# Scan stage: each bank's y product behind that bank's x*B products instead of all four behind the last bank

## The chip, the cores and the metric

The kernel runs on one core of a Trainium2 chip. The metric is the device time of one execution in microseconds; the runs shown are given by their median. The profile is of one execution, and its trace holds every instruction with its start and duration.

## What is computed

The reference is a chain of four blocks on 4096 tokens of 256 channels: a state-space layer, a routed feed-forward layer with eight experts, causal attention in latent form, and a gated feed-forward layer with sixteen experts, each added to its input and layer-normalised. The change lies in the first one, whose core is a recurrence over 2048 time steps (every other token):

```python
def step(h, xt):                       # h: 256 x 64, xt: 256
    h = jnp.tanh(h * A + xt[:, :, None] * Bm)
    y = h @ c_sum + Dv * xt            # c_sum: 64
    return (h, y)
h_last, ys = jax.lax.scan(step, h0, x_proj)
```

## The kernel before

The recurrence is cut into 16 chunks of 128 time steps (CHUNKS, LEN) that run side by side. Each chunk starts 20 steps early (WARM) from a state of zero, so that its state has settled when its own steps begin; later a comparison counts the elements where two chunks disagree at a seam, and a step-by-step version stands by for that case. So `scan_chunks` (line 287) makes 148 steps in t. The state of one step is 128 partitions (two halves of 64 states) by 128 channels by 16 chunks, kept in a ring of three in SBUF (`hist`, printed as h_ring by the profile).

A step is cut into four banks g of 32 channels, 512 columns each, and each bank goes through the engines in this order:

- TensorE, `products` (line 347): two matmuls of 256 columns write x*B of the bank into PSUM bank 4 + g (line 356, operands of type float32r, 128 weight columns). They wait until the tanh of the same bank of the step before has read that PSUM bank (h_ready).
- GpSimd (line 385) multiplies the old state by A for banks 0 to 2, VectorE (line 392, `decay`) for bank 3.
- VectorE, `add` (line 401), adds that to the PSUM bank, in the order add 0, add 1, decay, add 2, add 3.
- ScalarE (line 457) takes the tanh and writes the new state into the ring.

From step 20 on, TensorE also makes the y of the finished step: `outputs` (line 360) is called for step t-1 behind the products of step t. It has four float32 matmuls (line 367), one for each bank, over 512 columns, each with 32 weight columns. Bank g's result goes to PSUM partitions 32g to 32g+31 of one of two collecting banks, in which 16 steps add up. The trace shows each of these matmuls as two records, so 128 steps give 1024 records. `y_step` counts the finished steps of y. It is read by ScalarE (line 449), which may write a ring slot again only when the y of the step three back is done, and by VectorE (`turn_y`, line 403), which turns a collecting bank every 16 steps; `take_y` (line 409) then adds Dv*x into `xpT`. SyncE loads the next rows of x (line 283) as the products are counted.

Each engine runs its own queue in program order, and all of the order between engines is by semaphores. TensorE's queue for the scan is written out by the loop at lines 372 to 376:

```python
for t in range(STEPS + 1):
    if t < STEPS:
        products(t)
    if t - 1 >= WARM:
        outputs(t - 1)
```

Within `products` the wait before bank g is for G*(t-1)+g+1 tanh operations, and `outputs` waits once, for all four banks of its step.

Of the kernel before, what the change touches and what calls it, by code (L numbers as in the profile page):

```python
# [23 lines left out]
CHUNKS = 16  # L24
LEN = TP // CHUNKS
WARM = 20
XW = WARM + TP + LEN
BX = 4
BY = 16
JR, RR = 16, 8  # L30
# [256 lines left out]
def scan_chunks(nc, k, a):  # L287
# [5 lines left out]
    STEPS = WARM + LEN  # L293
    NBX = STEPS // BX
    NBY = LEN // BY
    G = 4
    GD = P // G
# [3 lines left out]
    with ExitStack() as ctx:  # L301
# [6 lines left out]
        xb_ready, pool_ha, dve_ha, u_ready, h_ready, y_step, y_turned, y_taken, warm_kept = (  # L308
            sem("ch_" + n) for n in ("xb", "pool_ha", "dve_ha", "u", "h", "y_step", "y_turned", "y_taken", "warm"))
        compared, counted, summed, told = (sem("ch_" + n) for n in ("compared", "counted", "summed", "told"))  # L310
        k.x_in = [sem(f"po_x_in{g}") for g in range(NG_LN)]
        ps = k.psum
# [7 lines left out]
        def state(t, d0, d1):  # L320
            return hist[:, t % RING, d0:d1, :]

        @block.sync
        def _(sp):
            loaded = 0
            for blk in range(2, NBX):
                for i, (b0, b1) in enumerate(X_RUNS):
                    if b0 == blk and i:
                        sp.wait_ge(k.rows_saved[i], 32)
                sp.wait_ge(xb_ready, G * BX * (blk - 1))  # L330
                load_x_rows(sp, k, a, blk)
                if blk >= 12 and loaded < NG_LN:
                    for i in range(1, len(X_RUNS)):
                        if loaded == 0:
                            sp.wait_ge(k.rows_saved[i], 32)
                    rows = slice(loaded * LNG // 2, (loaded + 1) * LNG // 2)
                    sp.dma_start(k.stream[:, :, :].rearrange("p (i j) c -> p i (j c)", j=2)[:, rows, :],
                                 a["x"].rearrange("(i p j) c -> p i (j c)", p=P, j=2)[:, rows, :]).then_inc(k.x_in[loaded], 16)
                    if loaded == 0:
                        sp.wait_ge(k.zeros_ready, 1)  # L340
                    sp.dma_start(a["inbox"][loaded * 1024:(loaded + 1) * 1024, :].rearrange("(s p) c -> p s c", p=P),
                                 k.zeros[:, :].unsqueeze(1).to_broadcast([P, 8, D])).then_inc(k.inbox_zeroed, 16)
                    loaded += 1

        @block.tensor
        def _(pe):
            def products(t):
                blk, tl = t // BX, t % BX
                if tl == 0:
                    pe.wait_ge(k.rows_in[blk % 2], 16 * JR * (blk // 2 + 1))  # L350
                for g in range(G):
                    if t:
                        pe.wait_ge(h_ready, G * (t - 1) + g + 1)
                    for m in (2 * g, 2 * g + 1):
                        half = (m % 2) * JR * CHUNKS
                        last = pe.matmul(ps[:, 4 + g, half:half + JR * CHUNKS], k.Bw[:, m, :],  # L356
                                         k.X[:, blk % 2, m, :, tl * CHUNKS:(tl + 1) * CHUNKS], start=True, stop=True)
                    last.then_inc(xb_ready, 1)

            def outputs(t):  # L360
                n = t - WARM
                by, tl = n // BY, n % BY
                if tl == 0 and by >= 2:
                    pe.wait_ge(y_turned, by - 1)
                pe.wait_ge(h_ready, G * (t + 1))
                for g in range(G):
                    last = pe.matmul(ps[GD * g:GD * (g + 1), 1 + by % 2, :], k.Wy[:, tl, :],
                                     state(t, GD * g, GD * (g + 1)).rearrange("p d c -> p (d c)"), start=(tl == 0), stop=(tl == BY - 1))
                last.then_inc(y_step, 1)

            pe.wait_ge(k.b_in, 16 * JR)
            for t in range(STEPS + 1):
                if t < STEPS:
                    products(t)
                if t - 1 >= WARM:
                    outputs(t - 1)
            pe.wait_ge(counted, 1)
            pe.matmul(ps[:, 4, 0:1], k.ones[:, :], count[:, :], start=True, stop=True).then_inc(summed, 1)

# [1977 lines left out]
```

## Time and profile before

| what | value |
|---|---|
| time, median of 3 runs | 3644.38 us (3641.85 to 3654.29) |
| the profiled execution | 3648.04 us |
| its span | 3646.5 us |
| mean granted clock of TensorE | 0.917 of full |
| instructions | 65770 |
| TensorE busy over the span | 87% |
| VectorE busy over the span | 74% |

Times in the profile are microseconds from the start of the span, unless they are marked ns. PE is TensorE's matmuls, PEld its weight loads, DVE is VectorE, ACT is ScalarE, POOL is GpSimd. The scan runs from about 79 to 548 us. PEclk is the share of TensorE's full clock that was granted. An operation's duration is that of its record; matmul records overlap, since the next one starts while the one before is still on its way out, so the time from start to start says more of their cost than the length of one. In a timeline, operations of one kind that follow each other are merged into one row with their count (x8), and the second number is the time from the first start to the last end.

### The profile page before, as it was taken

The page shows a single profiled execution, that of the slowest core. Times are in us where ns is not written, and L with a number is a line of the kernel's source. Part 1 is how long each engine was busy: PE and PEld are TensorE (multiplying, and loading weights), DVE is VectorE, ACT ScalarE, POOL GpSimd, SP SyncE. Part 2 cuts the span into 40 slices and gives each one's busy share as a digit, 9 for nine tenths or more (in the row PEclk, how much of TensorE's full clock was granted, in tenths as well). Part 3 has the DMA queues.
Part 4 walks back from the last instruction along what each step waited for, and adds up shares of the span by engine and source line. Part 5 has one row for each costly group of instructions (what it writes and reads, how often), then busy time and mean ns, then how long its engine had stood idle before and what let it go on. Part 6 is the DMA issues. An engine that isn't in the chain of part 4 may idle for free. (4 is left out here: it accounts for less than half of the span.)

```text
span 3646.5 us, 65770 instructions
## 1 busy us (share of the span) xinstructions
PE 3175.2 (87%) x24499; PEld 1952.6 (54%) x24499; DVE 2714.3 (74%) x4135; ACT 2051.6 (56%) x3846; POOL 1007.3 (28%) x1025
## 2 busy tenths in 40 slices
PE   5888887089995769999999999999999857999997
PEld 2544435068885644344444444444444335888886
DVE  5999996133343656888888888888998056888888
ACT  3777772054453323478788888888888712333333
POOL 2999992722123610001111111111111210000000
PEclk7699997599997875789999999999999978999999
DMA  5132001322222553002121212121200000000001
GB/s 178 23 95 86 21 18 40 143 96 81 75 75 88 183 135 42 5 15 40 23 40 23 40 25 38 25 39 24 39 14 12 19 9 18 9 13 13 9 13 46
DMA packets 139440, 176.02 MB, mean 48 GB/s; under 512 B 59567, under 2 KB 106947, under 8 KB 137200
## 3 DMA queue, kind: packets, MB, share of 16 engines
q1 hardware_dynamic: 118832, 128.91, 14.4%
q0 software_dynamic: 19584, 42.14, 3.7%
q10 hardware_dynamic: 768, 1.57, 0.4%
q8 instruction: 157, 2.57, 0.3%
q14 instruction: 99, 0.81, 0.1%
HBM read 103.05 MB, written 69.73 MB: 47 GB/s over the span
## 5 line engine op out<-in xcount | busy, mean ns | idle before, releaser
L1845 DVE TENSOR_REDUCE row_max<-psum 128x2 f32<-128x1024 f32 (+2 forms) x1152 | 1272.0, 1134 | 193.0 <-PE psum L1719 132.4
L1798 ACT ACTIVATE probs_T<-psum 128x512 f32<-128x512 f32 (+3 forms) x2304 | 1155.4, 562 | 332.0 <-PE psum L1743 182.8
L1763 PE MATMUL psum<-probs_T,v_all 128*17 128x256 f32 (+1 forms) x8704 | 695.0, 387 | 0.6 <-issue 0.6
L1719 PE MATMUL psum<-k_rows,q_rows 48*128 48x512 f32 (+3 forms) x2304 | 653.5, 472 | 38.3 <-DVE row_max L1845 20.9
L1743 PE MATMUL psum<-q_rows,k_rows 50*128 50x512 f32 (+3 forms) x2304 | 679.4, 435 | 2.7 <-DMA q_rows<-max_parts 2.7
L385 POOL TENSOR_TENSOR h_times_a<-h_ring,a_turned 128x512 f32<-128x512 f32 x441 | 452.4, 1069 | 74.4 <-ACT h_ring L457 74.4
L1743 PEld LDWEIGHTS psum<-q_rows,k_rows 50*128 50x128 f32 x2304 | 331.5, 191 | 251.9 <-ACT probs_T L1798 207.4
L457 ACT ACTIVATE h_ring<-psum 128x512 f32<-128x512 f32 x592 | 351.8, 598 | 132.3 <-DVE psum L401 105.4
L2093 PE MATMUL psum<-x_T,w_part 128*128 128x512 f32 x1632 | 403.3, 396 | 23.7 <-POOL w_part L2153 23.7
L1719 PEld LDWEIGHTS psum<-k_rows,q_rows 48*128 48x128 f32 x2304 | 280.1, 195 | 261.8 <-issue 167.2
L401 DVE TENSOR_TENSOR psum<-psum,h_times_a 128x512 f32<-128x512 f32 x588 | 375.2, 692 | 21.7 <-POOL h_times_a L385 21.3
L356 PE MATMUL psum<-x_spread,b_spread 128*128 128x256 f32 x1184 | 284.5, 350 | 81.4 <-ACT h_ring L457 51.1
L2093 PEld LDWEIGHTS psum<-x_T,w_part 128*128 128x128 f32 x1632 | 300.3, 190 | 84.0 <-POOL w_part L2153 23.8
L1763 PEld LDWEIGHTS psum<-probs_T,v_all 128*17 128x17 f32 x8704 | 169.1, 96 | 308.1 <-ACT probs_T L1798 161.2
L1688 POOL DMA_DIRECT2D o_raw<-o_acc x64 | 37.0, 578 | 1069.6 <-ACT o_acc L1810 1021.7
L356 PEld LDWEIGHTS psum<-x_spread,b_spread 128*128 128x128 f32 x1184 | 187.7, 207 | 258.8 <-ACT h_ring L457 207.4
L2192 DVE SCALAR_TENSOR_TENSOR stream<-psum,comb,stream 128x256 f32<-128x256 f32 x544 | 236.5, 477 | 0.6 <-PE psum L2105 0.6
L2105 PE MATMUL psum<-w_part,hidden_T 128*128 128x256 f32 x1632 | 218.2, 284 | 15.5 <-DVE hidden_T L2178 15.5
L2105 PEld LDWEIGHTS psum<-w_part,hidden_T 128*128 128x128 f32 x1632 | 213.4, 192 | 29.8 <-DVE hidden_T L2178 16.9
L911 PE MATMUL psum<-xeT_part,w_part 128*128 128x512 f32 x768 | 180.4, 394 | 25.8 <-ACT hT_part L952 13.1
L2129 ACT ACTIVATE hidden_T<-hidden_f 128x512 fp32r<-128x512 f32 x136 | 86.0, 632 | 204.4 <-DVE hidden_f L2173 204.4
L2153 POOL TENSOR_TENSOR w_part<-attn_T,w_part 128x768 fp32r<-128x768 f32 x17 | 31.4, 1850 | 600.1 <-ACT w_part L2117 492.9
(226 smaller groups left out, 3432.8 us busy)
## 6 DMA issues: line engine op xcount, KB each, us to landing
w_raw<-in_w SPq DMA_DIRECT2D x16, 1024.0 KB
qk_rows<-qk_split SPq DMA_DIRECT2D x64, 256.0 KB, 3.3
q_rows<-qk_rows SPq DMA_DIRECT2D x42, 256.0 KB, 12.1
k_rows<-qk_rows SPq DMA_DIRECT2D x42, 256.0 KB, 17.1
x_spread<-x_rows SPq DMA_DIRECT2D x592, 16.0 KB
inbox<-zeros SPq DMA_DIRECT2D x8, 1024.0 KB, 6.8
xe_sb<-inbox SPq DMA_DIRECT2D x8, 1024.0 KB, 5.9
outbox<-ye_sb POOLq DMA_DIRECT2D x8, 1024.0 KB, 10.3
```

The costliest lines, as they stand in the source:

```text
L356: last = pe.matmul(ps[:, 4 + g, half:half + JR * CHUNKS], k.Bw[:, m, :], k.X[:, blk % 2, m, :, tl * CHUNKS:(tl + 1) * CHUNKS], start=True, ...
L385: pool.tensor_tensor(ha[:, d0:d1, :], state(t - 1, d0, d1), k.A2[:, d0:d1].unsqueeze(2).to_broadcast([P, d1 - d0, CHUNKS]), ALU.mult).then ...
L401: dve.tensor_tensor(u(g), u(g), ha[:, GD * g:GD * (g + 1), :], ALU.add).then_inc(u_ready, 1)
L457: act.activation(state(t, GD * g, GD * (g + 1)), u(g), ACT.Tanh).then_inc(h_ready, 1)
L1719: last = pe.matmul(ps[:, bank_of_S(s, j), 0:width], q[at, b, i * P:(i + 1) * P], kk[at, b, mm * CH:mm * CH + width], start=True, stop=not ...
L1743: last = pe.matmul(ps[:, bank, o:CH], kk[at, b, kt * P:(kt + 1) * P], q[at, b, qc * CH + o:(qc + 1) * CH], start=True, stop=not diag)
L1763: last = pe.matmul(ps[at:at + HD + 1, 7, lo:HALF], k.v[:, kt, 2 * (n // 4) + j, :], pt[:, u % RING_P, j, HALF * half + lo:HALF * (half + 1 ...
L1798: act.activation(pt[:, u % RING_P, j, o:CH], ps[:, S_BANKS + at_item % RING_ST, o:CH], ACT.Exp, scale=SCALE).then_inc(taken, 1)
L1845: dve.tensor_reduce(mx[:, n % 4, heads[0]:heads[-1] + 1, QT * c + i % QT, mm], ps[:, banks, 0:width], AX.X, ALU.max).then_inc(maxed, 1)
L2093: last = pe.matmul(ps[:, 2 * half + c % 2, :], w_part[:, b, wp, at:at + INTER], xT[:, xp, h, c * CH:(c + 1) * CH], start=(n == 0 and h == ...
L2105: last = pe.matmul(ps[:, 4 + 2 * (c % 2) + s // 2, (s % 2) * D:(s % 2 + 1) * D], hT[:, c % 2, hp, s * P:(s + 1) * P], w_part[:, b, wp, WCO ...
L2192: last = dve.scalar_tensor_tensor(k.stream[:, n, :], ps[:, 4 + 2 * (c % 2) + s // 2, (s % 2) * D:(s % 2 + 1) * D], k.comb[:, bass.ds(e, 1) ...
```

## The change

`products` and `outputs` take the bank g as an argument, and the loop runs over the banks outside both. For each bank TensorE is now given the two x*B products of step t and then the y product of step t-1. The wait of `outputs` is for its own bank alone. The increment of `y_step` stays on the product of bank 3, and the wait for `y_turned` stays ahead of bank 0. The number and shape of the matmuls are the same.

```diff
--- before.py
+++ after.py
@@ -344,36 +344,36 @@
 
         @block.tensor
         def _(pe):
-            def products(t):
+            def products(t, g):
                 blk, tl = t // BX, t % BX
-                if tl == 0:
+                if tl == 0 and g == 0:
                     pe.wait_ge(k.rows_in[blk % 2], 16 * JR * (blk // 2 + 1))
-                for g in range(G):
-                    if t:
-                        pe.wait_ge(h_ready, G * (t - 1) + g + 1)
-                    for m in (2 * g, 2 * g + 1):
-                        half = (m % 2) * JR * CHUNKS
-                        last = pe.matmul(ps[:, 4 + g, half:half + JR * CHUNKS], k.Bw[:, m, :],
-                                         k.X[:, blk % 2, m, :, tl * CHUNKS:(tl + 1) * CHUNKS], start=True, stop=True)
-                    last.then_inc(xb_ready, 1)
-
-            def outputs(t):
+                if t:
+                    pe.wait_ge(h_ready, G * (t - 1) + g + 1)
+                for m in (2 * g, 2 * g + 1):
+                    half = (m % 2) * JR * CHUNKS
+                    last = pe.matmul(ps[:, 4 + g, half:half + JR * CHUNKS], k.Bw[:, m, :],
+                                     k.X[:, blk % 2, m, :, tl * CHUNKS:(tl + 1) * CHUNKS], start=True, stop=True)
+                last.then_inc(xb_ready, 1)
+
+            def outputs(t, g):
                 n = t - WARM
                 by, tl = n // BY, n % BY
-                if tl == 0 and by >= 2:
+                if tl == 0 and by >= 2 and g == 0:
                     pe.wait_ge(y_turned, by - 1)
-                pe.wait_ge(h_ready, G * (t + 1))
-                for g in range(G):
-                    last = pe.matmul(ps[GD * g:GD * (g + 1), 1 + by % 2, :], k.Wy[:, tl, :],
-                                     state(t, GD * g, GD * (g + 1)).rearrange("p d c -> p (d c)"), start=(tl == 0), stop=(tl == BY - 1))
-                last.then_inc(y_step, 1)
+                pe.wait_ge(h_ready, G * t + g + 1)
+                last = pe.matmul(ps[GD * g:GD * (g + 1), 1 + by % 2, :], k.Wy[:, tl, :],
+                                 state(t, GD * g, GD * (g + 1)).rearrange("p d c -> p (d c)"), start=(tl == 0), stop=(tl == BY - 1))
+                if g == G - 1:
+                    last.then_inc(y_step, 1)
 
             pe.wait_ge(k.b_in, 16 * JR)
             for t in range(STEPS + 1):
-                if t < STEPS:
-                    products(t)
-                if t - 1 >= WARM:
-                    outputs(t - 1)
+                for g in range(G):
+                    if t < STEPS:
+                        products(t, g)
+                    if t - 1 >= WARM:
+                        outputs(t - 1, g)
             pe.wait_ge(counted, 1)
             pe.matmul(ps[:, 4, 0:1], k.ones[:, :], count[:, :], start=True, stop=True).then_inc(summed, 1)
```

## Rows read from the trace of the kernel before

**Rows 1.** Page: busy us of each engine, share of span, instructions.

```profile
PE 3175.2 (87%) x24499; PEld 1952.6 (54%) x24499; DVE 2714.3 (74%) x4135; ACT 2051.6 (56%) x3846; POOL 1007.3 (28%) x1025
```

**Rows 2.** Windows, two stretches: busy per engine, PEclk, DMA share, GB/s.

```profile
120.00:150.00 30.00, 26.41 (x94) 18.00 (x92) 29.09 (x49) 23.64 (x43) 29.05 (x30) 0.56 0.09 19
...
200.00:300.00 100.00, 86.58 (x507) 40.98 (x508) 100.00 (x164) 74.92 (x126) 97.17 (x95) 1.00 0.43 126
```

**Rows 3.** Groups by line, 60-560 us: busy, mean ns | idle before.

```profile
L385 POOL TENSOR_TENSOR h_times_a<-h_ring,a_turned 128x512 f32<-128x512 f32 x441 | 452.4, 1069 | 74.4 <-ACT h_ring L457 74.4
L401 DVE TENSOR_TENSOR psum<-psum,h_times_a 128x512 f32<-128x512 f32 x588 | 375.2, 692 | 21.7 <-POOL h_times_a L385 21.3 <-PE psum L356 0.4
L457 ACT ACTIVATE h_ring<-psum 128x512 f32<-128x512 f32 x592 | 351.8, 598 | 132.3 <-DVE psum L401 105.4 <-PE psum L356 19.2
L356 PE MATMUL psum<-x_spread,b_spread 128*128 128x256 f32 x1184 | 284.5, 350 | 81.4 <-ACT h_ring L457 51.1 <-PEq L67 19.1
...
L367 PE MATMUL psum<-h_ring,y_weights 128*32 128x512 f32 x1024 | 137.1, 608 | 1.5 <-ACT h_ring L457 1.5
L392 DVE TENSOR_TENSOR h_times_a<-h_ring,psum 128x512 f32<-128x512 f32 x147 | 99.5, 677 | 0.0
...
L413 DVE SCALAR_TENSOR_TENSOR xpT<-xpT,Dv_sb,y_turned 128x256 f32<-128x256 f32 x16 | 12.5, 786 | 0.0
```

**Rows 4.** Waits, 79 to 545 us: total us, times, longest.

```profile
PEld psum L356 <- ACT h_ring L457: 207.4, 396, 1.5
...
DVE psum L401 <- POOL h_times_a L385: 21.3, 5, 20.2
```

**Rows 5.** Timeline of one step: start, us, engine, line, operation [idle <-releaser].

```profile
161.30 2.55 DVE L401 TENSOR_TENSOR psum<-psum,h_times_a 128x512 f32<-128x512 f32 x4
...
161.66 0.75 PE L356 MATMUL psum<-x_spread,b_spread 128*128 128x256 f32 x4
162.03 2.46 ACT L457 ACTIVATE h_ring<-psum 128x512 f32<-128x512 f32 x4 [0.60 <-DVE psum L401]
...
162.68 1.11 PE L356 MATMUL psum<-x_spread,b_spread 128*128 128x256 f32 x4 [0.28 <-ACT h_ring L457]
163.28 0.30 PEld L356 LDWEIGHTS psum<-x_spread,b_spread 128*128 128x128 f32 x2 [0.30 <-ACT h_ring L457]
...
163.72 1.06 PE L367 MATMUL psum<-h_ring,y_weights 128*32 128x512 f32 x8
...
164.71 0.53 PEld L356 LDWEIGHTS psum<-x_spread,b_spread 128*128 128x128 f32 x4 [0.84 <-issue]
164.71 0.75 PE L356 MATMUL psum<-x_spread,b_spread 128*128 128x256 f32 x4
```

**Rows 6.** Timeline of PE, four narrow looks inside that step.

```profile
162.68 0.51 PE L356 MATMUL psum<-x_spread,b_spread 128*128 128x256 f32 x2 [0.28 <-ACT h_ring L457]
...
163.72 0.62 PE L367 MATMUL psum<-h_ring,y_weights 128*32 128x512 f32 x2
...
163.72 0.64 PE L367 MATMUL psum<-h_ring,y_weights 128*32 128x512 f32 x4
...
164.17 0.61 PE L367 MATMUL psum<-h_ring,y_weights 128*32 128x512 f32 x4
```

**Rows 7.** Timeline of PE, full-width float32 products of 512 columns, line 214.

```profile
28.89 3.70 PE L214 MATMUL psum<-xsT,w_in_sb 128*128 128x512 f32 x8 [0.94 <-DVE xsT L173]
```

**Rows 8.** Timeline of PE, the first and the last two y bursts.

```profile
145.09 1.79 PE L367 MATMUL psum<-h_ring,y_weights 128*32 128x512 f32 x8
...
146.81 1.38 PE L356 MATMUL psum<-x_spread,b_spread 128*128 128x256 f32 x8
...
543.67 1.06 PE L367 MATMUL psum<-h_ring,y_weights 128*32 128x512 f32 x8
...
546.28 1.07 PE L367 MATMUL psum<-h_ring,y_weights 128*32 128x512 f32 x8 [1.55 <-ACT h_ring L457]
```

**Rows 9.** Line 401, 150-540 us: count: ns min/median/max, first, last start.

```profile
L401 DVE TENSOR_TENSOR psum<-psum,h_times_a x494: 670/691/700, 149.8 to 539.4; 128x512 f32<-128x512 f32 x165
```

## The prediction

> **What bounds the kernel now.** I read the page's busy shares first [rows 1]. Over the whole span PE leads with 87%, which says little: the change touches only the scan, some 400 of 3646 us, so I went to the sums of busy time over stretches of that stage [rows 2]. There the picture is another one. From 200 to 300 us VectorE is busy for 100.00 of 100 us, GpSimd for 97, PE for 86, ScalarE for 75, and PE's clock is granted in full (1.00, the 2.4 GHz level). The groups by line [rows 3] and the table of waits [rows 4] agree: line 401's adds are idle 21.7 us in the whole scan, and a single wait of 20.2 us makes up nearly all of it. PE is the one that waits: its weight loads of line 356 sat 207.4 us for ScalarE.
>
> One step of the scan [rows 5] shows the cadence. A y burst starts at 163.72; the products of the next step start at 164.71, those of this step started at 161.66, so a step takes 3.05 us. VectorE's five operations of a step (four adds, one decay, about 0.61 us apart) fill it. PE does its work in three pieces: four x*B products (banks 0 and 1), four more (banks 2 and 3, a pair behind each tanh), then eight y records. Over many steps the y bursts run from 145.09 to 543.67 us [rows 8], 126 intervals, so the mean step is 398.58 / 126 = 3.16 us; the 0.1 us over 3.05 is VectorE's turning and taking of y, line 413 in [rows 3] being part of it. So the bound is VectorE, with GpSimd just behind, and PE has some slack: it idles 0.28 us before its second piece [rows 5], waiting for a tanh, and is 86% busy.
>
> **The change, part by part.** The diff removes no product and adds none. It moves each y product from the end of the step to right behind its bank's pair of x*B products. The wait that it carries asks for the same count of h_ready as that pair's own wait (bank g of step t-1), so it is satisfied whenever PE gets there: no new waiting, price zero. Nothing of SP's or GpSimd's queues moves. The increment of y_step stays on the last of the four products, and its readers (the ring's reuse in ScalarE three steps later, the turning of y) have whole steps to spare: zero too.
>
> What is not free is the place. Today the four y products write four different strips of 32 PSUM partitions and use four different column strips of the array, and nothing stands between them. The narrow looks at one burst [rows 6] show what this gives: two records started at 163.72 span 0.62 us, four span 0.64, so the four starts lie 0.02 us apart in all; the second pass of all four begins at 164.17, and the whole burst of eight spans 1.06 us where one record alone is about 0.6. They run side by side. A float32 product with 512 columns is two passes, and a pass takes 0.45 us from start to start. Is that 0.45 the price of four sharing the array, so that one alone is quicker? The full-width float32 products of line 214, also 512 columns, say no: eight in a row span 3.70 us [rows 7], (3.70 - 0.59) / 7 = 0.44 us each, one at a time. A pass over 512 float32 columns costs 0.43 to 0.45 us whether it fills 128 columns of the array or 32. After the change an x*B pair that needs the whole array stands between any two y products, so they can no longer run side by side, and each pays both its passes alone.
>
> The price of a slot, from the same step. A lone y product: first pass at 163.72, x*B at 164.71, 0.99 us for the four staggered ones, less the stagger of 0.02: **0.97 us**. A pair of x*B products ahead of a y: weight load at 163.28, y at 163.72 [rows 5]: **0.44 us**. Both include the change from full width to strips and back. Four of each: 4 x (0.97 + 0.44) = **5.64 us** a step for PE.
>
> The Trainium skill, in "TensorEngine Tiling (Array Packing)", section "Key Properties", says that a change of tiling mode, not merely of the tile, drains the TensorE. This speaks against the change, which goes from two such changes in a step to eight. The trace fits in part, as the next x*B starts 0.54 us after a last pass whose record is 0.59 long; the rule taken in full is the drain rival below.
>
> Does anything else become late? With PE at 5.64 us a step, bank 3's pair starts at 3 x 1.41 = 4.23, ends 0.51 later [rows 6], its add takes 0.69 [rows 9] and its tanh 0.60 [rows 3]: done at 6.03 us, 0.4 us into the next step, while PE wants it at 4.23 us into that step. The other banks have as much room. GpSimd's three operations (3.2 us) and VectorE's five (3.05) now fit in the shadow of PE, and so do the turning and taking of y, so the mean step is 5.64, with nothing on top. PE alone is the bound.
>
> The sum. 127 steps carry y products between x*B products (steps 21 to 147; the last burst, of step 147, has none left to stand between and runs as before). 126 of them lengthen by 5.64 - 3.16 = 2.48 us: 312.5 us. In the last one only the way to bank 3's tanh counts. Now it ends when the last burst starts, at 546.28; that step began 2.06 us ahead of the burst at 543.67 (as 161.66 is ahead of 163.72), at 541.61, so it takes 4.67 us; then 6.03: +1.4. The first steps fall before the clock rises: the burst at 145.09 took 1.72 us to the next product at 146.81 [rows 8], against 0.99 later, and until then some 4 us of the first such step run at the lower clock (0.56 of full on average from 120 to 150 us against 1.00 later [rows 2], so mostly the 1.2 GHz level); I put 1.5 us on it, an estimate from these two gaps: 0.73 more for a y, and two y in that time. Together **+315 us**. The profiled execution was 3648.0 us (span 3646.5 us), so 3963; the median of the runs is 3.7 us lower than that execution, so **3960 us**, 1.087 times the time before.
>
> **The rivals.**
>
> *Weight loads slip under the y product.* The x*B pair costs 0.44 because its first weight load is exposed. If it ran while y streams, the pair would cost 0.33 (products inside a run of four are 0.12 us apart: 0.51 to the end of the second [rows 6], 0.75 for four [rows 5]). 4 x (0.33 + 0.97) = 5.20, 2.04 x 126 + 3 = +260: **3904 us**. Against it: at 164.71 the weight load starts together with its product, although bank 0's tanh, begun at 162.03, takes 0.60 [rows 3] and so had ended at 162.63; it could have gone ahead under the burst and did not [rows 5]. The Trainium skill, "TensorE: Matmul & The Clock Gate", section "The mechanism", lets a weight load be pulled ahead of products in flight when its row group is another or it goes to the background weight buffer; by the second of these this rival would hold, and that is why it has a chance at all against the row.
>
> *Full drain at every change.* Each piece waits for the record before it to end: y 0.45 + 0.59 = 1.04, the pair 0.51, 4 x 1.55 = 6.20, 3.04 x 126 + 3 = +386: **4030 us**. This is also what the drain rule named above would give if the records' modelled ends are the true ones. Against it: today's burst starts 0.44 after a pair whose span is 0.51, so it doesn't wait for that end.
>
> *Nothing is lost at a change.* Streaming alone: two passes of 0.43 and two products of 0.12, 4 x 1.10 = 4.40, +159: **3803 us**. No piece of the present trace comes that tight across a change.
>
> *A lone y is quicker than a burst.* If the four strips share one feed, a lone pass could go at the x*B products' rate, 0.12 us per 256 columns, 0.24 a pass: y 0.57, 4 x 1.01 = 4.04, +111: **3756 us**. Line 214 speaks against it.
>
> *Faster, the other side.* Bank 0's products stand 0.84 us behind the burst today. With the burst gone, and if PE keeps up, VectorE's adds may meet fewer PE writes in PSUM: from their median of 0.691 to their shortest, 0.670 us [rows 9], 4 x 0.021 x 127 = 11 us, **3634 us**; with PE keeping up and no such gain the time is **unchanged, 3644 us**. It decides at 4 x (0.44 + y) = 3.05, y = 0.32 us: a y product would have to cost less than one of its two passes does now. The same case covers a chip that still ran the y products of different strips side by side across the products between them.
>
> **How the numbers follow.** PE-bound at about 5.64 us a step: 0.62, own range 3930 to 3990 (a few hundredths either way in each of four slots). Weight loads hidden: 0.13. Full drain: 0.12. Nothing lost: 0.05. Lone y quicker: 0.04. Faster by the adds: 0.02. Unchanged: 0.02. The predicted time is the first case's, 3960. The range takes in the first three, 3895 to 4035, which is 0.87 of the chance and leaves out the far ones. A measurement of this kernel can tell about 0.3% (11 us) from no change. Faster by more than that 0.02, within it 0.02, slower 0.96.
>
> **What would show it right or wrong.** In the timeline of one step the eight y records should fall apart into four twos, each about 1.04 us long with 0.45 between its passes and an x*B pair between one and the next; a step from bank 0 to bank 0 should be near 5.64 us. The adds of line 401 should show about 2.5 us of idle per step, most of it put down to line 356, and GpSimd should fall from 97% to near 57% of the stretch; PE's busy share should rise above 95%. The steps up to 20, and all behind the scan, should be as before. A slot of 1.3 us instead of 1.41 means that weight loads were hidden; 1.55 means a drain; steps still at 3.16 us would mean that the y products still overlap, and the reasoning falls.

## The result and the profile after

The changed kernel takes 3953.98 us (median of 3 runs, 3938.04 to 3955.28) against 3644.38 us: ratio 1.0836, interval 1.0786 to 1.0886. It is slower by 310 us. The forecast was 3960 us, range 3895 to 4035. The profiled execution was 3938.04 us, the fastest of the three, with a span of 3936.3 us.

The page of the changed kernel, busy us by engine, answers to [rows 1]:

```profile
PE 3516.8 (89%) x24499; PEld 1997.5 (51%) x24499; DVE 2754.4 (70%) x4135; ACT 2052.1 (52%) x3846; POOL 1018.8 (26%) x1025
```

PE has 341.6 us more of busy records with the same number of instructions. VectorE has 40.1 us more and GpSimd 11.5; theirs is the same work in records that overlap less, as the groups by line below show. The windows of the scan (columns as in [rows 2]):

```profile
120.00:150.00 30.00, 26.72 (x75) 16.47 (x75) 26.72 (x44) 22.12 (x40) 27.95 (x28) 0.56 0.09 19
200.00:300.00 100.00, 100.00 (x284) 30.70 (x282) 61.79 (x92) 42.21 (x71) 55.96 (x53) 1.00 0.11 28
```

Up to 150 us little differs, since y begins at 143.12 us here and at 145.09 before. From 200 to 300 us PE is now busy for the whole 100 us, and VectorE has fallen from 100.00 to 61.79, GpSimd from 97.17 to 55.96. The bound has changed engines. The groups by line of the scan, which answer to [rows 3] (line 355 was 356, line 365 was 367):

```profile
L365 PE MATMUL psum<-h_ring,y_weights 128*32 128x512 f32 x1024 | 533.4, 606 | 0.4 <-ACT h_ring L457 0.4
L385 POOL TENSOR_TENSOR h_times_a<-h_ring,a_turned 128x512 f32<-128x512 f32 x441 | 464.1, 1057 | 375.8 <-ACT h_ring L457 375.8
L401 DVE TENSOR_TENSOR psum<-psum,h_times_a 128x512 f32<-128x512 f32 x588 | 406.2, 698 | 297.1 <-PE psum L355 257.9 <-POOL h_times_a L385 21.0
...
L355 PE MATMUL psum<-x_spread,b_spread 128*128 128x256 f32 x1184 | 313.5, 358 | 27.8 <-PEq L67 19.2 <-ACT h_ring L457 8.4
```

The y records of line 365 cover 533.4 us, against 137.1 before, while the length of one is the same (606 ns, 608 before): they no longer lie on top of each other. Line 401's adds idle 297.1 us, before 21.7. The table of waits from 79 to 860 us names what they wait for ([rows 4] for before):

```profile
PEld psum L355 <- issue: 340.3, 386, 20.0
DVE psum L401 <- PE psum L355: 257.2, 359, 1.4
...
DVE psum L401 <- POOL h_times_a L385: 21.0, 3, 20.4
```

The wait for GpSimd is the old one at the start; the wait of VectorE for line 355's products was 0.4 us before and is 257.2 now. The first line is about PE's own weight loads: in nearly all of its 386 cases the load of an x*B pair stood for 0.84 us with its tanh long done, which means that it did not start under the y product ahead of it (the rows at 202.17 below show one case). One step in the timeline of the changed kernel ([rows 5] for before; PE's rows and one of its weight loads):

```profile
200.76 0.51 PE L355 MATMUL psum<-x_spread,b_spread 128*128 128x256 f32 x2
...
201.20 1.04 PE L365 MATMUL psum<-h_ring,y_weights 128*32 128x512 f32 x2
...
202.17 0.30 PEld L355 LDWEIGHTS psum<-x_spread,b_spread 128*128 128x128 f32 x2 [0.84 <-issue]
202.18 0.51 PE L355 MATMUL psum<-x_spread,b_spread 128*128 128x256 f32 x2
...
202.61 1.05 PE L365 MATMUL psum<-h_ring,y_weights 128*32 128x512 f32 x2
...
203.59 0.51 PE L355 MATMUL psum<-x_spread,b_spread 128*128 128x256 f32 x2
...
206.41 0.51 PE L355 MATMUL psum<-x_spread,b_spread 128*128 128x256 f32 x2
```

This shows the whole change: x*B pair, two y records, x*B pair, two y records, and so on without a gap, from 200.76 to 206.41 us, which is 5.65 us for four slots of 1.41. Bank 3's y ends behind bank 3's pair as it did, but the other three now have a place each. The first steps with y, and the comparison that ends the scan (it started at 546.27 us before):

```profile
143.12 1.92 PE L365 MATMUL psum<-h_ring,y_weights 128*32 128x512 f32 x2
...
144.97 0.80 PE L355 MATMUL psum<-x_spread,b_spread 128*128 128x256 f32 x2
...
145.69 1.39 PE L365 MATMUL psum<-h_ring,y_weights 128*32 128x512 f32 x2
...
147.01 0.51 PE L355 MATMUL psum<-x_spread,b_spread 128*128 128x256 f32 x2
...
147.45 1.04 PE L365 MATMUL psum<-h_ring,y_weights 128*32 128x512 f32 x2
...
863.08 2.16 DVE L434 TENSOR_TENSOR h_times_a<-warm_end,h_ring 128x1920 f32<-128x1920 f32 x1 [0.66 <-ACT h_ring L457]
```

The first two slots with y, at the lower clock for the most part, take 1.85 + 0.72 and 1.32 + 0.44 us, against 1.41 later. The comparison starts 863.08 - 546.27 = 316.8 us later. So the scan lost 316.8 us, while the measured total lost 309.6 us in the medians and 290.0 us between the two profiled executions. The 27 us by which the last figure is smaller came back in one later stage, which the change doesn't touch. Its windows, from the attention's first score product to the first product of the last stage, in the changed kernel:

```profile
1650.00:3331.50 1681.50, 1568.58 (x15664) 731.89 (x15664) 1358.07 (x1576) 1197.18 (x2438) 247.60 (x353) 0.94 0.16 27
1650.00:1967.50 317.50, 292.75 (x2563) 131.59 (x2563) 276.03 (x276) 184.33 (x373) 19.48 (x29) 0.83 0.25 34
```

and in the kernel before:

```profile
1332.50:3041.50 1709.00, 1598.72 (x15664) 741.89 (x15664) 1359.09 (x1576) 1198.03 (x2438) 247.59 (x353) 0.92 0.16 27
1332.50:1650.00 317.50, 294.05 (x2269) 128.75 (x2271) 250.55 (x253) 161.57 (x328) 12.38 (x19) 0.72 0.20 28
```

1681.5 against 1709.0 us, with a granted clock of 0.94 in the place of 0.92; most of the difference is in the first 317.5 us (0.83 against 0.72). The instructions are the same, and the kernel before alone ranges from 3624.85 to 3664.16 us in 13 executions measured beside the experiments. Over the 13 traces of this case the stage takes 1681.5 to 1712.5 us, and the granted clock of its first 317.5 us goes from 0.83 to 0.72. The longest is the run with the waits alone (1712.5 us), and the run with the burst in the middle takes 1685.4, though both have the instructions of the kernel before behind the scan. The two profiled executions compared here happen to lie near opposite ends of that range. The stage is shorter where more of it is granted the 2.4 GHz level. What sets the level there wasn't tried. For the experiments below I therefore go by the start of the comparison at the end of the scan, which such changes later on don't reach; its own start varies by 1 to 2 us from kernel to kernel, as the scan's first product starts between 79.1 and 80.9 us.

### The profile page after: what moved, and what is told of

It is laid out like the page before. It is cut to its first block and busy times, and to the rows that moved or that the text cites. A ratio compares the mean times of both kernels' runs of the same rounds, so it can differ in the third digit from the quotient of the medians.

```text
span 3936.3 us, 65770 instructions
## 1 busy us (share of the span) xinstructions
PE 3516.8 (89%) x24499; PEld 1997.5 (51%) x24499; DVE 2754.4 (70%) x4135; ACT 2052.1 (52%) x3846; POOL 1018.8 (26%) x1025
## 5 line engine op out<-in xcount | busy, mean ns | idle before, releaser
L1763 PE MATMUL psum<-probs_T,v_all 128*17 128x256 f32 (+1 forms) x8704 | 682.2, 381 | 2.1 <-issue 2.1
L1719 PE MATMUL psum<-k_rows,q_rows 48*128 48x512 f32 (+3 forms) x2304 | 640.8, 464 | 38.8 <-DVE row_max L1845 21.0
L1743 PE MATMUL psum<-q_rows,k_rows 50*128 50x512 f32 (+3 forms) x2304 | 668.1, 428 | 4.3 <-DMA q_rows<-max_parts 3.7
L401 DVE TENSOR_TENSOR psum<-psum,h_times_a 128x512 f32<-128x512 f32 x588 | 406.2, 698 | 297.1 <-PE psum L355 257.9
L385 POOL TENSOR_TENSOR h_times_a<-h_ring,a_turned 128x512 f32<-128x512 f32 x441 | 464.1, 1057 | 375.8 <-ACT h_ring L457 375.8
L365 PE MATMUL psum<-h_ring,y_weights 128*32 128x512 f32 x1024 | 533.4, 606 | 0.4 <-ACT h_ring L457 0.4
L355 PE MATMUL psum<-x_spread,b_spread 128*128 128x256 f32 x1184 | 313.5, 358 | 27.8 <-PEq L67 19.2
```

Source lines behind the costliest of these rows:

```text
L385: pool.tensor_tensor(ha[:, d0:d1, :], state(t - 1, d0, d1), k.A2[:, d0:d1].unsqueeze(2).to_broadcast([P, d1 - d0, CHUNKS]), ALU.mult).then ...
L401: dve.tensor_tensor(u(g), u(g), ha[:, GD * g:GD * (g + 1), :], ALU.add).then_inc(u_ready, 1)
L1719: last = pe.matmul(ps[:, bank_of_S(s, j), 0:width], q[at, b, i * P:(i + 1) * P], kk[at, b, mm * CH:mm * CH + width], start=True, stop=not ...
L1743: last = pe.matmul(ps[:, bank, o:CH], kk[at, b, kt * P:(kt + 1) * P], q[at, b, qc * CH + o:(qc + 1) * CH], start=True, stop=not diag)
L1763: last = pe.matmul(ps[at:at + HD + 1, 7, lo:HALF], k.v[:, kt, 2 * (n // 4) + j, :], pt[:, u % RING_P, j, HALF * half + lo:HALF * (half + 1 ...
```

## The experiments

My theory: a y product that stands alone costs PE its two passes of streaming and two changes of mode (from the full array to strips of 32 columns, and back), and it is the number of separate bursts in a step that counts. The rivals: each y away from the end has its price, the waits have, or the price is all in the switching. The code below is shortened to the lines that place the products; start and stop flags, the layout of the widened weights and the loop's last turn are left out. "Comparison" is the start of the comparison that ends the scan, 546.3 us in the kernel before.

**Two and two.** Banks in pairs: x*B of two banks, then their two y products.

```diff
-for g in range(G):
-    if t < STEPS: products(t, g)
-    if t - 1 >= WARM: outputs(t - 1, g)
+for pair in ((0, 1), (2, 3)):
+    for g in pair:
+        if t < STEPS: products(t, g)
+    for g in pair:
+        if t - 1 >= WARM: outputs(t - 1, g)
```

> The banks are taken two by two: x*B of banks 0 and 1, y of banks 0 and 1, x*B of 2 and 3, y of 2 and 3. All work is done. Theory (what counts is how many separate y bursts a step has, since y products of different strips that follow each other run side by side): a slot of two pairs and two y products costs PE 0.44 + 0.24 + 0.98 = 1.66 us, so 3.32 us a step against VectorE's mean of 3.16, about 0.16 to 0.25 x 126 = 20 to 32 us more than before, 3665 to 3676 us. Rival (each y product in itself has its price as soon as it is not behind the last bank, or each bank's wait costs): near the changed kernel's 5.65 us a step, over 3900 us.

Measured: 3668.69 us (8 runs), ratio 1.0073 (1.0048 to 1.0098), comparison at 569.0 us. The timeline of PE:

```profile
200.03 0.75 PE L355 MATMUL psum<-x_spread,b_spread 128*128 128x256 f32 x4
200.70 1.05 PE L365 MATMUL psum<-h_ring,y_weights 128*32 128x512 f32 x4
201.69 0.76 PE L355 MATMUL psum<-x_spread,b_spread 128*128 128x256 f32 x4
202.37 1.05 PE L365 MATMUL psum<-h_ring,y_weights 128*32 128x512 f32 x4
203.35 0.76 PE L355 MATMUL psum<-x_spread,b_spread 128*128 128x256 f32 x4
```

200.03 to 203.35 us: 3.32 us a step, as forecast. Four y records span 1.05 us, no more than two do. Two of the four y products have left the end of the step, and the price is 23 us: the step was 3.16 us by VectorE, and only what PE needs above that is paid. A rival that charges for each product moved, a third of PE's growth from 2.17 (worked out below) to 5.65 us, would put this step, with two moved, near 4.5 us, and it falls.

**The waits alone.** The loop over the banks is run twice, first with all products, then with all outputs, each with its own wait.

```diff
 for g in range(G):
     if t < STEPS: products(t, g)
+for g in range(G):
     if t - 1 >= WARM: outputs(t - 1, g)
```

> The order of before (all x*B, then all four y), with the wait for h_ready split by bank as in the change. All work is done. Theory (the waits cost nothing, the place costs everything): the step stays at 3.16 us in the mean, the stage ends where it did (comparison at about 546 us), 3644 us within 0.3%. Rival (three more semaphore waits ahead of y products break the side-by-side start of the four): the burst grows from 1.06 us towards 3.6 us and the step to 5 us or more.

Measured: 3649.74 us, ratio 1.002 (0.9998 to 1.0043), comparison at 548.1 us with the scan's first product 1.4 us later than before. The burst is as it was:

```profile
303.65 1.07 PE L365 MATMUL psum<-h_ring,y_weights 128*32 128x512 f32 x8
```

The three added waits cost nothing that can be told apart from zero. The whole price is in the place.

**Full width.** The weights of y are widened by zeros, so that each product fills the array and no strip exists.

```diff
-last = pe.matmul(ps[GD * g:GD * (g + 1), 1 + by % 2, :], k.Wy[:, tl, :],
+last = pe.matmul(ps[:, 1 + by % 2, :], k.Wy[:, tl, 96 - GD * g:96 - GD * g + P],
```

> The changed kernel's order, but each y product has 128 weight columns, of which 96 are zero, so that it writes all four strips (adding zeros to three) and the array is never split into strips. All work is done, with the same result. It tells what the changes between strips and full width cost from what the lost running side by side costs. If the change of mode costs what the gaps in the trace suggest (0.1 us at each end of a piece and 0.1 us of exposed weight load), PE needs 4 x (2 x 0.43 + 2 x 0.12) = 4.40 us a step instead of 5.65, and the comparison at the end of the scan starts near 546 + 126 x 1.24 = 703 us; total near 3800 us. If the gaps come from something else (alternating data types, the wait, the semaphore), the step stays at 5.65 us and the total at about 3950 us. In neither case does it go below 4.3 us, as nothing runs side by side.

Measured: 3788.99 us, comparison at 703.9 us (703 expected). The timeline of PE:

```profile
200.63 0.81 PE L355 MATMUL psum<-x_spread,b_spread 128*128 128x256 f32 x2
201.27 1.02 PE L365 MATMUL psum<-h_ring,y_weights 128*128 128x512 f32 x2
201.73 0.80 PE L355 MATMUL psum<-x_spread,b_spread 128*128 128x256 f32 x2
202.37 0.59 PE L365 MATMUL psum<-h_ring,y_weights 128*128 128x512 f32 x1
```

From pair to pair it is 1.10 us, 4.40 a step. So with nothing but zeros added, four times the columns of weights, the same order is 1.25 us a step faster: that is the price of the eight changes between strips and full width, 0.16 us each. It includes the weight load of each pair: here the load of the pair at 201.73 starts at 201.70, when the y's second pass (201.27 + 0.43) has just begun, while in the changed kernel it starts 0.52 us after that pass (201.65 and 202.17). How the 0.16 us divides between that load and whatever else a change costs isn't shown. (The records of the pair span 0.81 us here, 0.51 there; the starts, not the lengths, carry the cost.) What is left of the loss is the running side by side.

**One strip.** The order of before; all four y products of a step go to the same strip.

```diff
-last = pe.matmul(ps[GD * g:GD * (g + 1), 1 + by % 2, :], k.Wy[:, tl, :],
+s = tl % G
+last = pe.matmul(ps[GD * s:GD * (s + 1), 1 + by % 2, :], k.Wy[:, tl, :],
```

> The order and waits of before, with the four y products of a step all written to one and the same strip (strip t mod 4) instead of four. Left out by that: y itself is wrong (banks are mixed), so later stages work on other data; the work in the scan is the same. It takes away the running side by side and nothing else. Theory: eight y passes one after the other, 7 x 0.45 + 0.54 = 3.7 us, and the eight x*B products in a row 1.16 us, so 4.85 us a step, and the comparison at the end of the scan starts near 546 + 126 x 1.7 = 760 us. Rival (PE interleaves them anyway, or the price of the change was only the switching): the step stays at 3.16 us and the comparison at 546 us.

Measured: 3823.7 us, comparison at 744.7 us. PE:

```profile
202.12 1.25 PE L356 MATMUL psum<-x_spread,b_spread 128*128 128x256 f32 x8
203.30 3.62 PE L368 MATMUL psum<-h_ring,y_weights 128*32 128x512 f32 x8
206.85 1.24 PE L356 MATMUL psum<-x_spread,b_spread 128*128 128x256 f32 x8
```

The burst spans 3.62 us in place of 1.06, the step is 206.85 - 202.12 = 4.73 us. I had 4.85, since I took 0.45 us a pass from the staggered burst; back to back in one strip a pass costs (3.62 - 0.59) / 7 = 0.43, next to 0.44 for line 214's [rows 7]. Without any added change of mode, and in the old order, taking away the side by side alone costs 198 us of the 317.

**Full width, y last.** Both at once: full-width y in the order of before.

> Full-width y products (96 of 128 weight columns zero, all work done, same result) in the order of before: all x*B, then the four y products. The y products can't run side by side, and there are no strips. Theory: with nothing to run side by side and no change of mode, the place of the y products doesn't matter; PE needs the same 4.40 us a step as with the products interleaved, and the comparison at the end of the scan starts within some 5 us of 704. Rival (interleaving has a price of its own, by data type or by the alternation of weight loads): PE needs clearly less than 4.40 here, 3.9 us or below, and the comparison starts before 645 us.

Measured: 3803.91 us, comparison at 705.3 us, 1.4 us from the interleaved one, with a first product 0.5 us later. PE:

```profile
304.71 1.53 PE L355 MATMUL psum<-x_spread,b_spread 128*128 128x256 f32 x8
306.08 3.60 PE L365 MATMUL psum<-h_ring,y_weights 128*128 128x512 f32 x8
309.11 1.54 PE L355 MATMUL psum<-x_spread,b_spread 128*128 128x256 f32 x8
```

The step is 309.11 - 304.71 = 4.40 us, as in the interleaved order. Where there is nothing to run side by side and no mode to change, the place of the y products costs nothing that shows. Interleaving in itself is free, so the rival with a price for alternation falls. The same step gives the price of a change a second time: one strip, in this order and with two changes, takes 4.73 us, 0.33 more, which is again 0.16 a change.

**Half the columns.** The changed order, each y over 256 columns.

```diff
+cols = slice(tl // 8 * GW // 2, (tl // 8 + 1) * GW // 2)
-... ps[GD * g:GD * (g + 1), 1 + by % 2, :] ...
+... ps[GD * g:GD * (g + 1), 1 + by % 2, cols] ...
```

> The changed kernel with each y product over 256 of its 512 columns (the first half of the columns in the first 8 of 16 steps, the second half in the others). Left out: half of y, so later stages work on other data. Number of y products, waits and switches as in the changed kernel. Theory (a lone y product costs PE its two passes of streaming, plus fixed gaps): each pass is 0.21 us shorter, a slot 1.41 - 0.43 = 0.98 to 0.99, a step 3.96 us, and the comparison at the end of the scan starts near 863 - 126 x 1.70 = 649 us. Rival (the price is in latencies, waits or the drain, not in streaming): the step stays above 5 us and the comparison after 780 us.

Measured: 3745.41 us, comparison at 647.4 us (649 expected). PE:

```profile
299.91 0.51 PE L355 MATMUL psum<-x_spread,b_spread 128*128 128x256 f32 x2
300.35 0.62 PE L366 MATMUL psum<-h_ring,y_weights 128*32 128x256 f32 x2
300.89 0.51 PE L355 MATMUL psum<-x_spread,b_spread 128*128 128x256 f32 x2
```

A slot is 0.98 us, 0.43 less for two passes of 256 columns less. The cost of a lone y is streaming, column for column; the fixed part of the slot stays.

**The burst in the middle.** The whole burst, one step late, behind bank 1.

```diff
 for g in range(G):
     if t < STEPS: products(t, g)
-    if t - 1 >= WARM: outputs(t - 1, g)
+    if g == 1 and t - 2 >= WARM:
+        for b in range(G): outputs(t - 2, b)
```

> The four y products stay together, but the burst of step t-2 stands behind bank 1's x*B products of step t, in place of that of step t-1 behind bank 3's. All work is done. Theory (one unbroken burst a step costs PE 0.99 us wherever it is, and VectorE sets the step): PE needs about 3.0 us a step, VectorE 3.05; bank 2's products come up to 0.3 us later than its add could use them, or just in time: the step stays at 3.16 to 3.2 us, the comparison at the end of the scan starts between 546 and 553 us, total within 0.3% of before. Rival (it is moving y away from the end of the step that costs): a step of 3.5 us or more, the comparison after 585 us.

Measured: 3644.1 us (10 runs), ratio 0.9989 (0.9958 to 1.002), comparison at 547.5 us. An unbroken burst can stand elsewhere for nothing that shows, and nothing is won by it either.

**Thin y.** The order of before, y cut to one column in 14 of 16 steps.

> The order of before, with the y products cut to one of 512 columns in 14 of 16 steps. Left out: most of y, so later stages work on other data. It shows what the burst at the end of the step costs in the kernel before. Theory (VectorE sets the step): no gain beyond a few us, the comparison at the end of the scan starts between 538 and 546 us. Rival (the burst is on the path today, so spreading it in the right way could pay): a step of 2.9 us or less, the comparison before 520 us.

Measured: 3661.54 us, comparison at 555.3 us. Theory and rival both missed: the theory had 538 to 546, the rival less than 520. The window from 200 to 300 us, and PE in it:

```profile
200.00:300.00 100.00, 86.42 (x492) 62.78 (x496) 97.98 (x161) 73.10 (x124) 95.69 (x94) 0.56 0.40 116
```

```profile
303.29 0.24 PE L368 MATMUL psum<-h_ring,y_weights 128*32 128x1 f32 x8
303.51 1.11 PE L356 MATMUL psum<-x_spread,b_spread 128*128 128x256 f32 x4
305.30 1.39 PE L356 MATMUL psum<-x_spread,b_spread 128*128 128x256 f32 x4 [0.69 <-ACT h_ring L458]
```

The burst has shrunk to 0.24 us, but the granted clock is 0.56, mostly the 1.2 GHz level, where the kernel before had 1.00. The adds (line 402) waited 7.4 us for PE from 150 to 540 us, in eight waits of up to 1.06 us, seven of them some 52 us, or 16 steps, apart. The seven stand where bursts were left at their full 512 columns: the one at 192.83 us spans 1.94 us in place of 1.06, and the x*B products behind it come too late for the add of bank 0. With the scan's first product 0.9 us later, that makes 8.3 of the 9 us by which the scan ended later. So the thin bursts gained nothing, and the few full ones cost more at the lower clock.

**Half the columns, y last.** The same question with less taken away.

> The order of before, each y product over 256 of its 512 columns as in the half-column run of the changed order. Left out: half of y, so later stages work on other data. The run with y cut to one column lost time while its granted clock in the scan was 0.56 of full in place of 1.00; this one is to show the same cut with less taken from PE. Theory (the burst is not on the path; the late end of the thin run came from the clock): if the clock stays at 1.00 in the scan, the comparison starts within 2 us of 546; if it falls, near 555 as with the thin y. Rival (a shorter burst in itself brings a gain): with the clock at 1.00 the comparison starts before 540 us.

Measured: 3632.08 us (one run), comparison at 548.0 us. The clock:

```profile
200.00:300.00 100.00, 75.91 (x499) 43.69 (x499) 99.63 (x164) 74.67 (x127) 96.81 (x95) 0.95 0.41 120
300.00:400.00 100.00, 79.78 (x509) 46.24 (x510) 99.91 (x164) 74.75 (x126) 97.11 (x95) 0.90 0.18 50
```

PE's busy share is 76 to 80% and the granted clock 0.95 and 0.90. It lies between the two cases of the expectation, and so does not separate them cleanly: the scan's first product starts 1.4 us late and the comparison 1.7 us late, so half a burst wins nothing. VectorE is busy for 99.63 and 99.91 of 100 us in these windows, so it sets the step and there was nothing to win; that the burst is off the path in the kernel before is shown within 2 us.

**Three and one; three bursts.** The rule in the open: with one burst, PE's step is 1.18 us of x*B (202.12 to 203.30 in the one-strip run) and 0.99 of y, 2.17 us; each more should add 1.16.

```diff
-    if t - 1 >= WARM: outputs(t - 1, g)
+    if t - 1 >= WARM:
+        for b in ((), (), (0, 1, 2), (3,))[g]: outputs(t - 1, b)   # three and one
+        for b in ((0,), (1,), (), (2, 3))[g]: outputs(t - 1, b)    # three bursts
```

> Two bursts a step, split unevenly: y of banks 0, 1, 2 behind bank 2's x*B, y of bank 3 behind bank 3's. All work is done. Theory (PE's step is 2.17 us with one burst and 1.16 us more for each further burst, whatever its size): 3.33 us a step as with two and two, the comparison at the end of the scan starts near 569 to 575 us. Rival (it is the number of y products away from the end that counts, three here against two in the even split): later than 600 us.

> Three bursts a step: y of bank 0 behind bank 0, of bank 1 behind bank 1, of banks 2 and 3 behind bank 3. All work is done. By the same rule 2.17 + 2 x 1.16 = 4.49 us a step, the comparison starts near 546 + 126 x 1.33 + 1 = 715 us. A rival in which the price grows otherwise than by bursts (first split dear, others cheap, or the reverse) would miss this by 30 us or more.

Measured: 3657.92 us and comparison at 571.8 us for three and one; 3809.84 us and 716.0 us for three bursts (715 expected). PE with three bursts:

```profile
200.83 0.76 PE L355 MATMUL psum<-x_spread,b_spread 128*128 128x256 f32 x4
201.51 1.05 PE L365 MATMUL psum<-h_ring,y_weights 128*32 128x512 f32 x4
202.50 0.51 PE L355 MATMUL psum<-x_spread,b_spread 128*128 128x256 f32 x2
...
203.91 0.51 PE L355 MATMUL psum<-x_spread,b_spread 128*128 128x256 f32 x2
...
205.33 0.75 PE L355 MATMUL psum<-x_spread,b_spread 128*128 128x256 f32 x4
```

200.83 to 205.33 us is 4.50 us. So steps of 2.17 (room below VectorE's 3.05), 3.32, 4.50 and 5.65 us for one to four bursts: 1.15 to 1.18 more for each. Three and one takes 3.33 us a step (its six x*B records start at 201.26 and again at 204.59), two and two 3.32; the comparisons are 2.8 us apart.

## Why the prediction held, point by point

- *What bounds the kernel.* VectorE before, with PE's 2.17 us of need beside its 3.05: a burst of half the columns ends the scan no earlier, with VectorE as busy as before. One reading was loose: I read PE's slack off one idle stretch of 0.28 us and 86% of busy time. Its need is 0.88 us less than VectorE's 3.05; the tails of the records reach into its waits and make it look fuller.
- *No price for the waits.* Shown by the run with the waits alone.
- *The slot, 0.97 + 0.44 = 1.41 us.* Measured 1.41 in the changed kernel (202.18 to 203.59). The step, forecast at 5.64, is 5.65.
- *A pass costs the same alone.* The rival of a shared feed falls with the one-strip and the half-column runs: 0.43 us a pass of 512 columns, half of it for 256.
- *The full drain.* Each slot would be 1.55 us; it is 1.41. The full-width run puts 0.16 us on each change. The Trainium skill, "TensorEngine Tiling (Array Packing)", section "Key Properties", says that a change of tiling mode drains the engine. The trace agrees in so far as each change has a price, of 0.16 us, and not with a wait for the modelled end of the record, which would make the slot 1.55.
- *Weight loads under y.* A y's successor still starts its weight load with its product (202.17 and 202.18). In the full-width run the first weight load of a pair is out of the way, and the pair and y cost 1.10. So here the loads hid where the mode stayed, and in no row shown across a change of mode.
- *The sum.* 126 x 2.48, the last step and the slow first steps: 315 us forecast, 316.8 measured at the comparison. The first steps cost what was put on them: from the first y at 143.12 to the third at 147.45 it is 4.33 us, where two slots are 2.82, so 1.5 us more.
- *What missed.* The profiled execution was forecast at 3963 us and was 3938. The step that failed is "all behind the scan, should be as before": attention came 27.5 us shorter at a higher granted clock, which nothing here ties to the change, since the stage varies by 31 us over the traces. The median, 3953.98 for 3960, has this in it too: the scan's loss was forecast within 2 us by its working, and that the total came within 6 us is in part luck. VectorE's idle time was forecast at 2.5 us a step; its rows show 38.2 of 100 us, 2.2 of 5.65, as adds that start apart no longer overlap in their records. And my expectation for the thin y took the clock of the scan at 1.00 for granted. From 200 to 500 us it was 1.00 in every run but two, the thin y and the half columns placed last, which took work from PE while it was waiting for the others anyway; with half the columns in the changed order, where PE never waits, it stayed at 1.00.
- *Smaller slips.* The 207.4 us of waiting [rows 4] are those of the weight loads; PE's products themselves waited 51.1 us for ScalarE [rows 3]. The 0.84 us in the case of the faster adds is the idle time of the weight load; bank 0's products start 0.99 us behind the start of the burst. The sum for a quicker lone y leaves out the 3 us that the other rivals have for the ends of the scan. None of these touches the forecast.

## What to carry to other kernels

Products that write different strips of the array run side by side only while nothing stands between them; before such a burst is split, count the bursts of a step, not the products. Here one more burst costs PE about 1.16 us a step: 0.86 for two passes that no longer share, 0.3 for two changes of mode. Of the first such burst only about 0.16 us a step was paid, as VectorE's 3.16 us covered the rest. And an engine's need is read from starts in a stretch in which it is never kept waiting, since its busy share overstates it.

## What was not expected of the hardware

With work taken from TensorE its granted clock was lower: with y cut to one column it was 0.56 in the scan in place of 1.00, and 0.95, 0.90 and 0.97 in the three stretches of 100 us from 200 us on with half the columns placed last (one execution each). The thin run ended its scan at 555.3 us against 546.3, as the bursts left at full length took 1.94 us in place of 1.06. Zero-padding strips to full width made the interleaved order 1.25 us a step faster, though each y loads four times the weight columns.
